# Attention with a gated FFN on eight cores: another order of work in the first sequence and in the last two blocks

**Profile.** How to read it: one execution, slowest core, us unless ns; L and a number is a source line. 1 busy time by engine, 2 the same in 40 slices (tenths; PEclk the granted TensorE clock), 3 DMA queues, 4 the chain that set the end, 5 groups by cost and what they waited for, 6 DMA issues and landing times.

```text
span 617.0 us, 12959 instructions; the slowest of 8 cores (613.3 to 617.0 us)
## 1 busy us (share of the span) xinstructions
PE 593.5 (96%) x4531; PEld 354.4 (57%) x4531; DVE 380.2 (62%) x617; ACT 291.2 (47%) x474; POOL 169.7 (28%) x154
## 2 busy tenths in 40 slices
PE   1898999999999999999999999999999999999996
PEld 1886665555555556555557666455555655555563
DVE  3887874767767677577744311565666656665664
ACT  3768837455465463553554421344433333344440
POOL 2500563222434335223245710002211111112203
PEclk9999999999999999999999999999999999999999
DMA  7993770978989999999995830276676678765576
GB/s 219 330 306 105 121 189 0 161 154 198 242 164 173 229 198 234 189 191 209 218 205 148 176 66 1 49 156 138 137 164 158 158 151 160 145 162 137 138 162 181
DMA packets 192880, 102.11 MB, mean 166 GB/s; under 512 B 179248, under 2 KB 179248, under 8 KB 192304
## 3 DMA queue, kind: packets, MB, share of 16 engines
q1 hardware_dynamic: 190512, 93.68, 69.6%
q10 hardware_dynamic: 2304, 7.60, 4.7%
HBM read 40.44 MB, written 16.78 MB: 93 GB/s over the span
## 4 chain that ended last, share of the span: by engine, by line
PE 92%; DVE 3%; DMA 2%; issue 1%; ACT 1%; SPq 0%; DVEq 0%; ACTq 0%
PE W L480 18%; PE W L479 18%; PE W L501 4%; PE W L503 4%; PE W L502 4%; PE PS L461 4%; PE PS L459 4%; PE PS L460 4%; PE PS L370 2%; PE PS L374 2%; PE W L485 2%; PE PS L372 2%; PE W L428 2%; PE W L430 2%; PE W L429 2%; PE W L518 2%
## 5 line engine op out<-in xcount | busy, mean ns | idle before, releaser
L480 PE MATMUL W<-q_sb,xTl 128*128 128x512 bf16 x512 | 194.1, 379 | 0.0
L479 PE MATMUL W<-q_sb,xTh 128*128 128x512 bf16 x512 | 194.1, 379 | 0.0
L1140 POOL TENSOR_TENSOR xio<-G,xio 128x1024 f32<-128x1024 f32 x31 | 73.0, 2356 | 302.7 <-DVE G L681 286.3
L966 ACT ACTIVATE A_sb<-PS,nmax 128x1024 f32<-128x1024 f32 x64 | 70.7, 1111 | 126.5 <-DVE nmax L708 126.5
L720 DVE TENSOR_TENSOR Al<-A_sb,Ah 128x1024 bf16<-128x1024 f32 x64 | 84.2, 1350 | 56.7 <-ACT Ah L942 56.7
L705 DVE TENSOR_REDUCE nm<-PS 128x1 f32<-128x1024 f32 x64 | 78.1, 1224 | 18.7 <-PE PS L461 16.8
L480 PEld LDWEIGHTS W<-q_sb,xTl 128*128 128x128 bf16 x512 | 50.1, 98 | 60.3
L479 PEld LDWEIGHTS W<-q_sb,xTh 128*128 128x128 bf16 x512 | 50.1, 98 | 60.3
L503 PE MATMUL W<-ATl,Vh 128*128 128x128 bf16 x496 | 84.7, 219 | 0.0
L502 PE MATMUL W<-ATh,Vl 128*128 128x128 bf16 x496 | 84.7, 219 | 0.0
L501 PE MATMUL W<-ATh,Vh 128*128 128x128 bf16 x496 | 84.7, 219 | 0.0
(11 more groups left out here) (148 smaller groups left out, 953.2 us busy)
## 6 DMA issues: line engine op xcount, KB each, us to landing
xio<-x SPq DMA_DIRECT2D x32, 512.0 KB, 4.1
y<-xio SPq DMA_DIRECT2D x31, 512.0 KB, 3.1
xin<-x SPq DMA_DIRECT2D x20, 512.0 KB, 7.9
xin<-x ACTq DMA_DIRECT2D x12, 512.0 KB, 4.4
arena<-kern SPq DMA_DIRECT2D x4, 1024.0 KB, 10.9
ATh<-Ah SPq DMA_TRANSPOSE x64, 3.8
ATl<-Al SPq DMA_TRANSPOSE x64, 3.7
xio<-va SPq DMA_DIRECT2D x1, 576.0 KB, 11.8
```

The lines of the kernel that those rows point to most:

```text
L479: e.matmul(ps, xT_chunk(xTh, c, b), mv_, start=c == 0, stop=False)
L480: e.matmul(ps, xT_chunk(xTl, c, b), mv_, start=False, stop=False)
L966: e.activation(A_sb[:, h * 1024:(h + 1) * 1024], PS[:, h * 1024:(h + 1) * 1024], Act.Exp, bias=nmax[:, i:i + 1], scale=1.0, accum_out=asum ...
L1140: e.tensor_tensor(xio[b % 2], G[b % 2][:, :], xio[b % 2], Alu.add).then_inc(g_out, 1)
```

**Timings so far.**

| what | before |
|---|---|
| median of 3 runs, lowest to highest | 621.19 us, 616.56 to 730.1 |
| the profiled execution's time | 618.52 us |
| its span, slowest of 8 cores | 617.0 us (cores 613.3 to 617.0) |
| TensorE matmul, busy | 593.5 us, 96% |
| VectorE, busy | 380.2 us, 62% |
| ScalarE, busy | 291.2 us, 47% |
| GpSimd, busy | 169.7 us, 28% |
| granted clock of TensorE, all cores | 0.998 to 0.999 |
| chain that ended last | PE 92%, DVE 3%, DMA 2%, issue 1%, ACT 1% |

**Reference program.**

```python
xn = layernorm(x)                                  # x: 16 x 2048 x 1024, float32
q, k, v = xn @ w_q, xn @ w_k, xn @ w_v             # head of 128
A = softmax((q @ k.T) / sqrt(128))
s = ((A @ v) * head_dim_mask) @ w_o
w = simulate_quantize_int4(kernel)                 # 1024 x 1024
g = silu(xn @ w + bias + (xn @ a) @ b)             # rank 16
y = x + s * g
```

**Modification.** In the first sequence the transposes of blocks 7 to 11 stand elsewhere among the projections and factors, and the factors of the third group stand before and after its query projection; VectorE and ScalarE follow in their programs. In the second sequence the last two blocks (30 and 31, LAST is 31) are taken out of the loop and written out in an order of their own. Block 31 gets its gate in xin[1] and its residual row and output in xin[0], loaded ahead, and block 30's AV gets a PSUM bank of its own.

```diff
         xa_transposes(0)
         x_transposes(6)
         v_and_xa(1, 0, 0)
+        x_transposes(7)
         v_and_xa(1, 0, 1)
-        x_transposes(7)
         v_and_xa(1, 1, 0)
         v_and_xa(1, 1, 1)
+        q_proj(1)
         x_transposes(8)
         x_transposes(9)
-        q_proj(1)
         xa_transposes(1)
+        k_proj(1)
         x_transposes(10)
         x_transposes(11)
-        k_proj(1)
+        v_and_xa(2, 0, 0)
+        v_and_xa(2, 0, 1)
         q_proj(2)
-        for i in range(2):
-            for j in range(2):
-                v_and_xa(2, i, j)
+        v_and_xa(2, 1, 0)
+        v_and_xa(2, 1, 1)
         k_proj(2)
         xa_transposes(2)
...
         attention(NTB)
-        wo(2 * NTB - 2)
-        av(2 * NTB - 1)
-        wo(2 * NTB - 1)
+
+        scores(LAST - 1)
+        wo(LAST - 3)
+        ffn(LAST - 1, 0)
+        scores(LAST)
+        ffn(LAST - 1, 1)
+        av(LAST - 2)
+        ffn(LAST, 0)
+        wo(LAST - 2)
+        av(LAST - 1)
+        av(LAST)
+        wo(LAST - 1)
+        ffn(LAST, 1)
+        wo(LAST)
...
+        maxima(LAST - 1)
+        w_half(LAST - 3, 0)
+        w_half(LAST - 3, 1)
+        differences(LAST - 1)
+        gate(LAST - 1, 0)
+        row_scale(LAST - 1)
+        maxima(LAST)
+        differences(LAST)
+        gate(LAST - 1, 1)
+        h_low(LAST - 2)
+        gate(LAST, 0)
+        row_scale(LAST)
+        w_half(LAST - 2, 0)
+        w_half(LAST - 2, 1)
+        h_low(LAST - 1)
+        w_half(LAST - 1, 0)
+        h_low(LAST)
+        w_half(LAST - 1, 1)
+        gate(LAST, 1)
         w_half(LAST, 0)
         w_half(LAST, 1)
...
+        a_exp_half(LAST - 1, 0)
+        a_exp_half(LAST - 1, 1)
+        a_high(LAST - 1, 0)
+        a_high(LAST - 1, 1)
+        gate_tanh(LAST - 1, 0)
+        a_exp_half(LAST, 0)
+        a_high(LAST, 0)
+        a_exp_half(LAST, 1)
+        a_high(LAST, 1)
+        gate_tanh(LAST - 1, 1)
+        h_high(LAST - 2)
+        gate_tanh(LAST, 0)
+        h_high(LAST - 1)
         h_high(LAST)
+        gate_tanh(LAST, 1)
```

More of the change, by code:

```diff
@@ L138, in build_nc @@
     st_y = [sem(f"st_y{i}") for i in range(2)]
-    st_last = sem("st_last")
+    ld_last, st_last = sem("ld_last"), sem("st_last")
     ld_va, ld_wq, ld_wk, ld_wo = sem("ld_va"), sem("ld_wq"), sem("ld_wk"), sem("ld_wo")
@@ L252, in h_bank, with gate_of, out_of, wait_res @@
     def h_bank(b):
-        return PS[:, 0:128] if b == LAST else W[3][:, 0:128]
+        if b >= LAST - 1:
+            return PS[:, 0:128] if b == LAST else PS[:, 1536:1664]
+        return W[3][:, 0:128]
+    def gate_of(b):
+        return xin[1] if b == LAST else G[b % 2]
+    def out_of(b):
+        return xin[0][:, :] if b == LAST else xio[b % 2]
+    def wait_res(e, b):
+        if b == LAST:
+            e.wait_ge(ld_last, 16)
+        else:
+            e.wait_ge(ld_res[b % 2], 16 * (b // 2 + 1))
     def wo_bank(b, h):
@@ L337, in sync_program @@
             x_transposes(b)
+        e.dma_start(out_of(LAST), x_hbm[LAST * 128:(LAST + 1) * 128, :]).then_inc(ld_last, 16)
         for b in range(NTB, 2 * NTB):
@@ L343, in sync_program @@
                 y_store(b - 2)
-            res_load(b)
+            else:
+                res_load(b)
         y_store(LAST - 1)
@@ L347, in sync_program @@
         e.dma_start(y_hbm[LAST * 128:(LAST + 1) * 128, 0:512],
-                    xio[LAST % 2][:, 0:512]).then_inc(st_y[LAST % 2], 16)
+                    out_of(LAST)[:, 0:512]).then_inc(st_y[LAST % 2], 16)
         for i in range(2):
@@ L488, in av @@
         def av(b):
-            if b == LAST:
-                e.wait_ge(a_exp, 2 * b + 2)
+            if b >= LAST - 1:
+                e.wait_ge(a_exp, 2 * LAST + 2)
             elif b > 0:
@@ L514, in wo @@
                         e.wait_ge(v_w, 2 * (b - 1) + 1)
+                elif b == LAST - 1:
+                    e.wait_ge(v_w, 2 * b)
                 ps = wo_bank(b, h)
@@ L520, in attention @@
         def attention(b0):
-            for b in range(b0, b0 + NTB):
+            for b in range(b0, min(b0 + NTB, LAST - 1)):
                 scores(b)
@@ L525, in attention @@
                 ffn(b, 0)
-                if b == LAST:
-                    av(b - 1)
                 ffn(b, 1)
-                if b > b0 and b != LAST:
+                if b > b0:
                     av(b - 1)
@@ L680, in w_half @@
                 e.wait_ge(v_g, 2 * b + 2)
-            e.scalar_tensor_tensor(G[b % 2][:, hs], wo_bank(b, h), rs[:, b:b + 1],
-                                   G[b % 2][:, hs], Alu.mult, Alu.mult).then_inc(v_w, 1)
+            e.scalar_tensor_tensor(gate_of(b)[:, hs], wo_bank(b, h), rs[:, b:b + 1],
+                                   gate_of(b)[:, hs], Alu.mult, Alu.mult).then_inc(v_w, 1)
         def gate(b, h):
@@ L687, in gate @@
             e.wait_ge(a_th, 2 * b + h + 1)
-            if h == 0 and b >= 2:
+            if h == 0 and b >= 2 and b != LAST:
                 e.wait_ge(g_out, b - 1)
@@ L692, in gate @@
                 e.wait_ge(g_wkl, 1)
-            e.scalar_tensor_tensor(G[b % 2][:, hs], tanh_sb[:, hs], 1.0, W[h][:, :], Alu.add,
+            e.scalar_tensor_tensor(gate_of(b)[:, hs], tanh_sb[:, hs], 1.0, W[h][:, :], Alu.add,
                                    Alu.mult).then_inc(v_g, 1)
@@ L698, in h_low, with maxima, differences, row_scale @@
             e.tensor_tensor(hTl[:, :], h_bank(b), hTh[:, :], Alu.subtract).then_inc(v_hl, 1)
-        def attention(b0):
[L701 to L709, removed]
+        def maxima(b):
+            i = b % 2
+            for h in range(2):
+                e.wait_ge(p_s, 2 * b + h + 1)
+                e.tensor_reduce(nm2[:, 2 * i + h:2 * i + h + 1], PS[:, h * 1024:(h + 1) * 1024],
+                                AX.X, Alu.max).then_inc(v_mx, 1)
+            e.wait_ge(v_mx, 2 * b + 2)
+            e.tensor_reduce(nmax[:, i:i + 1], nm2[:, 2 * i:2 * i + 2], AX.X, Alu.max,
+                            negate=True).then_inc(v_nm, 1)
+        def differences(b):
+            for h in range(2):
+                hs = slice(h * 1024, (h + 1) * 1024)
+                e.wait_ge(a_ah, 2 * b + h + 1)
+                if b >= 1:
+                    e.wait_ge(t_a[h], 32 * b)
+                e.tensor_tensor(Al[:, hs], A_sb[:, hs], Ah[:, hs],
+                                Alu.subtract).then_inc(v_al, 1)
+        def row_scale(b):
+            i = b % 2
+            e.tensor_scalar(asum[:, i:i + 1], asum2[:, 2 * i:2 * i + 1],
+                            asum2[:, 2 * i + 1:2 * i + 2], None, Alu.add).then_inc(v_as, 1)
+            e.wait_ge(v_as, b + 1)
+            e.reciprocal(arec[:, i:i + 1], asum[:, i:i + 1]).then_inc(v_rc, 1)
+            e.wait_ge(v_rc, b + 1)
+            e.tensor_scalar(rs[:, b:b + 1], arec[:, i:i + 1], invsc[:, 2:3], None,
+                            Alu.mult).then_inc(v_rs, 1)
+        def attention(b0):
+            for b in range(b0, min(b0 + NTB, LAST - 1)):
+                maxima(b)
                 if b >= b0 + 2:
@@ L714, in attention @@
                     stats(STATS[b])
[L715 to L723, removed]
-                gate(b, 0)
[L725 to L731, removed]
+                differences(b)
+                gate(b, 0)
+                row_scale(b)
                 gate(b, 1)
-                if b > b0 and b != LAST:
+                if b > b0:
                     h_low(b - 1)
@@ L764, in vector_program @@
         xa_copy(0)
+        x_low(6)
         stats(10)
-        x_low(6)
+        x_low(7)
         va_low(1, 0)
-        x_low(7)
         stats(11)
         va_low(1, 1)
+        q_low(1)
+        stats(12)
         x_low(8)
         x_low(9)
-        stats(12)
+        xa_copy(1)
         stats(13)
-        q_low(1)
-        xa_copy(1)
+        k_low(1)
+        stats(14)
         x_low(10)
         x_low(11)
-        stats(14)
         stats(15)
-        k_low(1)
         kernel_max(0)
@@ L788, in vector_program @@
         kernel_max(1)
+        va_low(2, 0)
         kernel_max(2)
@@ L791, in vector_program @@
         kernel_max(3)
-        va_low(2, 0)
         va_low(2, 1)
@@ L843, in vector_program @@
         attention(NTB)
-        w_half(2 * NTB - 2, 0)
-        w_half(2 * NTB - 2, 1)
-        h_low(2 * NTB - 1)
+        maxima(LAST - 1)
[17 more added lines that the diff above has]
+        gate(LAST, 1)
         w_half(LAST, 0)
@@ L850, in vector_program @@
         e.wait_ge(v_w, 2 * LAST + 2)
-        e.wait_ge(ld_res[LAST % 2], 16 * NTB)
-        e.tensor_tensor(xio[LAST % 2][:, 512:1024], G[LAST % 2][:, 512:1024],
-                        xio[LAST % 2][:, 512:1024], Alu.add).then_inc(v_out, 1)
+        wait_res(e, LAST)
+        e.tensor_tensor(out_of(LAST)[:, 512:1024], gate_of(LAST)[:, 512:1024],
+                        out_of(LAST)[:, 512:1024], Alu.add).then_inc(v_out, 1)
     def scalar_program(e):
@@ L952, in gate_tanh, with a_exp_half @@
                          scale=invsc[:, 2:3]).then_inc(a_th, 1)
```

(56 more changed lines are left out.)

**Predicted.** The prediction took TensorE to bound the kernel, busy for 593.5 of 617.0 us. Its terms, -1.2 - 0.5 + 2.0 = +0.3 us, were nothing measurable, so it forecast 618 us, 613.5 to 623.

**Outcome.** Run time went up by 1.0%.

The kernel became slower: 625.31 us median (624.6 to 625.61, 4 runs) against 620.63 us before (four runs by now, three of them 616.56 to 621.19 and one 730.1), a ratio of 1.0104 with a 95% interval of 1.0076 to 1.0131, that is some 6.4 us (4.7 to 8.1). The profiled execution took 625.61 us. All cores moved: the median span of the cores of the two dies went from 614.8 and 614.7 us to 622.4 and 621.9 us. The granted clock of TensorE, averaged over the span, went from 0.998 to 0.999 down to 0.993 to 0.995.

A forecast was written before the change was run, and what follows sets the result against it.

The forecast's parts named there:

- I count 1.2 us won: First sequence: waits of TensorE for normalized rows (1.4 us) and a low half (1.1 us) mostly shrink, 1.2 us won.
- rows 8 and 9: First sequence: the earlier second query projection gives ScalarE 5.2 us more for these rows, removing most of a 1.4 us wait.
- transpose 7: First sequence: it comes earlier for the factors, but only two short groups separate it from use; part of a wait may stay.
- The named way to a slower end: Last two blocks: their chain slips by several waits at once, each transpose late, 632 us; slower by over 2% had chance 0.02.
- 2.0 us of new waiting: Last two blocks: wo(29) may start near 599.5 while TensorE is there at 597.5, about 2 us of new idle time.
- the wait of 1.0 us at the end: End of the kernel: the wait for hTl goes, as an FFN half now precedes the last output projection; 1.0 us.
- the later tanh and gate: End of the kernel: FFN end to scaling takes 1.5 us, so only some 0.5 us of the 1.0 us is kept.

**Why the prediction was wrong.**

The prediction was 618 us, 613.5 to 623, no measurable difference; measured were 625.31 us, 1.04% slower.

**The main cause.** TensorE waits 5.4 us in the first sequence, ahead of the third query projection, for the low halves of row blocks 10 and 11, and while it idles its granted clock falls from 1.00 to 0.50, so that the projection takes 7.35 instead of 5.2 us on core 3, and 6.8 to 8.1 on others. The wait was made on ScalarE and VectorE, not on TensorE. The change placed ScalarE's high copies of blocks 10 and 11 behind the normalization of block 13, which itself waits for VectorE's statistics of that block, and it placed VectorE's low halves of 10 and 11 behind the statistics of block 14. TensorE had ended the transposes at 63.2 us; the low halves were there at 71.4. With the normalization of block 13 moved behind the high copies and all else as changed, the wait fell to 1.5 us, the clock stayed up, and the kernel took 620.26 us, 0.17% over the kernel before. With the statistics of block 14 moved behind the low halves instead, the wait fell to 3.9 us, the clock fell again, and the kernel took 624.14 us, 1.04% over the one before on its chip; with both moves the wait was gone. So ScalarE's order makes 3.9 of the 5.4 us and VectorE's 1.5. With the new order of the first sequence alone it took 625.1 us (0.9% over), with the new order of the last two blocks alone 619.57 us (0.04% over).

**The step that failed** was "I count 1.2 us won": the first sequence entered the sum with -1.2 us of old waits, and new waiting there stood at nothing, without a reason. Measured was a new wait of 5.4 us with a projection 2.2 us longer behind it; with the new order of the first sequence alone the kernel was 0.9% slower, some 5.6 us. The step took the waits of the old trace, asked which of them the new order of TensorE would remove, and left it there. It followed rows 8 and 9 and transpose 7 (the rows that wait for ScalarE to normalize them, and the transposes that the factors read) and never laid the new programs of ScalarE and VectorE beside TensorE's for blocks 10 and 11. The -1.2 itself came out in number: the waits for normalized rows, 1.4 us, are gone, and the wait of the factors grew from 1.1 to 1.5 us, which leaves 1.0 us won. But in part this was luck. The prediction put the whole 1.4 us down to blocks 8 and 9, which the moved query projection helps; 0.72 us of it was a wait before the transposes of block 6, ahead of that projection in both kernels, and ScalarE now normalizes block 6 earlier in its own program. That this is what removed it was not tested. ScalarE's order, which the prediction left out, may so have won there what it lost several times over at blocks 10 and 11.

**The named way to a slower end** was another one: the chain of the last two blocks slipping, at 632 us. That chain did not slip.

**The last two blocks were read rightly.** The forecast was 2.0 us of new waiting for the low half of block 29's head output; 1.5 was measured. It said that the wait of 1.0 us at the end goes and that the later tanh and gate take half of it back (the stretch from tanh to scaling, 605.54 to 606.95, is 1.4 us and not the 1.5 that it put down, which changes nothing). The 1.0 us wait went; from TensorE's last matmul to the end of the span it took 6.3 us (617.71 to 624.0) against 5.6 (611.39 to 617.0), 0.7 more, where the prediction gave back 0.5. Together that is 1.2 us by the two traces, of different cores, against the forecast 1.5; the runs of this half alone allow -0.6 to +1.1 us.

**The sum by the traces.** Waits of the first sequence: +5.4, +0.4 at the factors, -1.4 for rows, so +4.4. The slow projection, on core 3: +2.2. The last two blocks: +1.5 - 1.0 + 0.7 = +1.2. In all +7.8 us, against +7.2 to +7.6 in the median span of the cores and 6.4 (4.7 to 8.1) in the times.

**Why the repaired order is no gain either.** With ScalarE's order mended, the waits of the stage sum to 4.0 us (1.5 at the factors, 1.5 at the projection, 1.0 at the transposes of the low-rank input) against 3.0 before (1.4 for normalized rows, 1.1 at the factors and 0.5 in two short ones). That fits the 0.2 to 1.8 us that this kernel was slower, the last two blocks included. With VectorE's order mended too, the wait before the projection vanished, but the one at the low-rank transposes grew to 2.5 us, the clock fell behind it on six of the eight cores, and the kernel took 622.6 us where the one before took 617.65 on the same chip. These transposes wait for VectorE, which was busy with hardly a gap from 69.55 to 82 us, with four maxima over the FFN weights among it. What TensorE's order could win in this stage is given back at VectorE's queue.

**What to carry to other kernels.**

When the order of one engine is changed, write down for each thing it will consume when the producer's own program reaches it: a copy that stands behind another block's chain waits for that chain, however free its inputs are. Where TensorE bounds the kernel, as it does here, the waits of the old trace tell what a new order of it can win, at most their sum; what it can lose is not in them and has no such bound. Look up for each of these waits which block it belongs to, too: half of the 1.4 us here was not where the prediction put it. An idle stretch of TensorE is dearer than its length if the clock falls in it: here 5.4 us of waiting cost some 2 us more, and repeated work in the gap was enough to save those.

**What was not expected of the hardware.**

A wait of 1.5 us left the clock at 1.00, waits of 3.9 and 5.4 us were followed by 0.50 on the profiled cores, and one of 2.5 us, the same on all eight cores, was followed by a fall on six of them and by none on cores 1 and 7 (whole-span clock 0.996 and 0.999). Even behind the wait of 3.9 us the fall is not certain: in a further execution of that kernel, one without a trace, two cores show 0.999 over the span where the others show 0.993 to 0.996. So the same program with the same wait can pay for it on one core and not on another, and the slowest core sets the time.
